# Two attention/feed-forward layers: the first attention's stack transfers merged, and the barrier ahead of the first feed-forward removed

**Profiler page.** One profiled execution on the slowest core, in us unless ns is written; L12 is line 12 of the kernel. 1 busy time (PEld: TensorE's weight loads), 2 busy tenths in 40 slices (PEclk: granted clock), 3 DMA queues, 4 the chain that ended last, 5 costly groups with the idle time before them and its releaser, 6 DMA issues.

```text
span 1268.8 us, 23147 instructions
## 1 busy us (share of the span) xinstructions
PE 998.9 (79%) x7533; PEld 834.8 (66%) x7572; DVE 679.4 (54%) x1655; ACT 494.1 (39%) x1062; POOL 411.8 (32%) x540
## 2 busy tenths in 40 slices
PE   3779999989886799999999668986970439979930
PEld 3557777777664688888888556654860438868820
DVE  4567677777743354444443456745870314446633
ACT  2145555555444333333332235434320125535510
POOL 5234344444423200000000356513446630034235
PEclk8789899999988799999999778878555659999975
DMA  6444343434330620000000166521012323346534
GB/s 211 127 132 125 119 142 123 140 123 142 118 115 3 250 90 1 1 1 0 0 1 1 43 157 144 135 52 30 1 47 103 104 96 117 117 124 194 177 110 128
DMA packets 105855, 121.93 MB, mean 96 GB/s; under 512 B 15558, under 2 KB 96972, under 8 KB 105676
## 3 DMA queue, kind: packets, MB, share of 16 engines
q1 hardware_dynamic: 88396, 93.84, 24.8%
q0 software_dynamic: 6144, 16.79, 4.3%
q10 hardware_dynamic: 11232, 10.23, 2.4%
HBM read 64.04 MB, written 56.10 MB: 95 GB/s over the span
## 4 chain that ended last, share of the span: by engine, by line
PE 52%; SPq 12%; DVE 9%; issue 8%; DMA 6%; another core or an unknown queue 5%; POOL 4%; ACT 3%; POOLq 0%; DVEq 0%; ACTq 0%
SPq L757 7%; PE bank L1457 5%; PE bank L1458 5%; PE bank L1459 5%; PE bank L1887 3%; SPq L766 3%; PE bank L1513 2%; PE bank L1515 2%; PE bank L1516 2%; PE bank L1889 2%; PE bank L1888 2%; DMA scr<-a_split 2%; PE bank L344 2%; POOL m_yg L1967 2%
## 5 line engine op out<-in xcount | busy, mean ns | idle before, releaser
L490 ACT ACTIVATE a_prob<-bank 128x512 f32<-128x512 f32 x192 | 104.3, 595 | 98.4 <-PE bank L323 98.3
L601 DVE TENSOR_REDUCE a_negm<-bank 128x2 f32<-128x512 f32 (+1 forms) x192 | 123.0, 682 | 33.3 <-PE bank L291 32.8
L1967 POOL DMA_INDIRECT m_yg<-sorted_out,m_rows x64 | 60.7, 949 | 170.5 <-DMA sorted_out<-m_y 122.9
L1457 PE MATMUL bank<-f_xF_hi,wff_hi 128*128 128x512 f32 x256 | 103.3, 403 | 1.4 <-DVE f_xF_lo L1420 1.4
L1458 PE MATMUL bank<-f_xF_lo,wff_hi 128*128 128x512 f32 x256 | 101.9, 398 | 0.0
L1459 PE MATMUL bank<-f_xF_hi,wff_lo 128*128 128x512 f32 x256 | 101.8, 398 | 0.0
L1480 DVE TENSOR_TENSOR f_hf<-bank,f_sg 128x512 f32<-128x512 f32 x64 | 44.2, 691 | 100.0 <-PE bank L1459 81.7
L1905 DVE TENSOR_TENSOR m_h<-bank,m_sg 128x176 f32<-128x176 f32 (+1 forms) x156 | 35.6, 270 | 110.2 <-ACT m_sg L1896 102.9
L704 POOL TENSOR_SCALAR_AFFINE_SELECT a_prob<-a_prob 128x1024 f32<-128x1024 f32 x64 | 68.4, 1092 | 50.7 <-ACT a_prob L490 50.3
L1472 ACT CAST f_h_hi<-f_hf 128x512 fp32r<-128x512 f32 x64 | 39.7, 620 | 96.3 <-DVE f_hf L1480 96.3
L1835 POOL DMA_INDIRECT sorted_in<-m_xn,m_rows x64 | 61.9, 967 | 31.3 <-issue 19.1
(11 more groups left out here) (246 smaller groups left out, 2983.4 us busy)
## 6 DMA issues: line engine op xcount, KB each, us to landing
scr<-a_split SPq DMA_DIRECT2D x64, 256.0 KB, 2.7
a_Q<-scr SPq DMA_DIRECT2D x192, 64.0 KB, 2.2
a_K<-scr SPq DMA_DIRECT2D x192, 64.0 KB, 2.2
m_xt<-sorted_in SPq DMA_DIRECT2D x78, 128.0 KB
sorted_out<-m_y ACTq DMA_DIRECT2D x78, 128.0 KB, 2.1
sorted_in<-f_zeros SPq DMA_DIRECT2D x12, 768.0 KB, 8.5
pair<-b_split SPq DMA_DIRECT2D x16, 256.0 KB, 3.1
out<-x_res SPq DMA_DIRECT2D x32, 128.0 KB
```

What stands on the lines that cost most here:

```text
L490: nc.scalar.activation(o, src, ACT.Exp, scale=float(HD) ** -0.5).then_inc(S.exps, 1)
L601: nc.vector.tensor_reduce(R.negm[:, p, j, heads[0]:heads[0] + n], ps[bank][:, :].rearrange("p (h k) -> p h k", h=n), axis=AX.X, op=ALU.max ...
L1457: pe.matmul(o[:, :], wh, xh, start=(c == 0), stop=False)
L1967: nc.gpsimd.indirect_dma_start(R.yg[:, t % 4, k, :], None, ys[g][:, :], bass.IndirectOffsetOnAxis(ap=R.rows[:, k, t:t + 1], axis=0)).then_ ...
```

**Timings so far.**

- median of 3 runs: 1263.7 us (1261.13 to 1355.55)
- profiled execution: 1270.57 us, its span 1268.8 us
- PE busy: 998.9 us, 79% of the span
- DVE busy: 679.4 us, 54%
- ACT busy: 494.1 us, 39%
- POOL busy: 411.8 us, 32%
- q1, the DMA queue of SP: 88396 packets, 93.84 MB

**Computes.**

```python
# x: (16, 256, 256)
q, k, v = h @ wq, h @ wk, h @ wv          # h = layernorm(x); 16 heads of 16
q, k = apply_rope(q), apply_rope(k)
scores = einsum('bqhd,bkhd->bhqk', q, k) / 4 + causal
x = x + (softmax(scores) @ v) @ wo
gate, up = split(layernorm(x) @ w_gate_up.T)   # 2 x 1024
x = x + (silu(gate) * up) @ w_down.T
```

**Modification.** It has two parts.

1. The DRAM scratch gets a third copy, [2 * P, 3, T]: for each row of Q it holds hi, lo, hi, for each row of K lo, hi, hi. `sp_out` writes three DMAs for each of Q and K instead of two. `sp_half` then lays a stack of four heads by one DMA of 48 partitions (192 KB): 4 DMAs a half instead of 12. The order of the parts in a stack changes, the sum is the same.
2. The barrier ahead of the feed-forward is gone, and with it the extra step. `first_ln`, the first block's normalization, its transposes and their splits stand in step 15. `pe_end`, `act_end`, `v_end`, `p_end` hold the end of sequence 15 mixed with the first two parts of block 0 (`begun` leaves them out of the block's own step). Block 0's transposes use bank 5 instead of 6. The attention's tiles are laid in another order in memory, so that what block 0 writes early isn't in use. The later barriers stay.

```diff
-        dram = [nc.dram_tensor(f"scr{b}{p}", [2, 2 * P, T], F32, kind="Internal").ap()
+        dram = [nc.dram_tensor(f"scr{b}{p}", [2 * P, 3, T], F32, kind="Internal").ap()
...
-                    pe.wait_ge(S.half0, s * 192 + 192)
+                    pe.wait_ge(S.half0, s * 64 + 64)
...
+            def last(t):
+                return isinstance(t, int) and t == NSEQ - 1
+            def pe_end(pe):
+                t, q, up = NSEQ, 1, after.layer["up"]
+                pe_av(pe, t - 1, q, 2)
+                pe_av(pe, t - 1, q, 3)
+                up(pe, 0)
+                pe_oN(pe, t - 1, 6, [0])
+                pe_oN(pe, t - 1, 7, [1])
+                pe.wait_ge(S.exps, NSEQ * U)
+                up(pe, 1)
+                pe_oT(pe, t - 1, 6)
+                pe_out(pe, t - 1, 6)
...
                 core(3)
+                if last(t):
+                    after.layer["xT"](pe, 0)
...
                 core(5)
+                if last(t):
+                    after.layer["xT"](pe, 1)
...
+                if last(t):
+                    after.layer["xn"](act)
                 exps(3)
+                if last(t):
+                    after.layer["xT_hi"](act, 0)
...
+                if last(t):
+                    after.layer["xT_hi"](act, 1)
+            def act_end(act):
+                silu, hi = after.layer["silu"], after.layer["h_hi"]
+                act_o(act, NSEQ - 1, 1)
+                silu(act, 0)
+                hi(act, 0)
+                act_oT(act, NSEQ - 1, 6)
+                silu(act, 1)
+                hi(act, 1)
...
                     v_m_half(dve, t, 1)
+                if last(t):
+                    first_ln(dve, "dve", layer, after.layer)
                 maxima(0)
...
                 maxima(3)
+                if last(t):
+                    after.layer["xT_lo"](dve, 0)
...
+                if last(t):
+                    after.layer["xT_lo"](dve, 1)
+            def v_end(dve):
+                h, lo = after.layer["h"], after.layer["h_lo"]
+                v_on(dve, NSEQ - 1, 6, [0])
+                v_on(dve, NSEQ - 1, 7, [1])
+                h(dve, 0)
+                lo(dve, 0)
+                v_oT(dve, NSEQ - 1, 6)
+                h(dve, 1)
+                lo(dve, 1)
+                v_res(dve, NSEQ - 1, 6)
...
                     p_causal(pool, t - 1, 1 - p, 3)
+                if last(t):
+                    first_ln(pool, "pool", layer, after.layer)
...
                 sp.wait_ge(S.qkT_lo, s * A.RB + b + 1)
-                n = A.NCH * T
-                for r in range(2):
-                    sp.dma_start((scrk if b else scrq)[p][r].rearrange("(c p) t -> p c t", p=P)[:, 0:A.NCH, :],
-                                 R.split[:, b, r, 0:n].bitcast(F32).rearrange("p (c t) -> p c t", t=T))\
-                        .then_inc((S.k_out if b else S.q_out), 16)
+                dst = (scrk if b else scrq)[p].rearrange("(c p) i t -> p c i t", p=P)
+                hi, lo = (R.split[:, b, r, :].bitcast(F32).rearrange("p (c t) -> p c t", t=T) for r in range(2))
+                if b:
+                    sp.dma_start(dst[:, :, 0, :], lo).then_inc(S.k_out, 16)
+                    sp.dma_start(dst[:, :, 1, :], hi).then_inc(S.k_out, 16)
+                    sp.dma_start(dst[:, :, 2, :], hi).then_inc(S.k_out, 16)
+                else:
+                    sp.dma_start(dst[:, :, 0, :], hi).then_inc(S.q_out, 16)
+                    sp.dma_start(dst[:, :, 1, :], lo).then_inc(S.q_out, 16)
+                    sp.dma_start(dst[:, :, 2, :], hi).then_inc(S.q_out, 16)
             def sp_half(sp, s, hf, p):
                 done = S.half1 if hf else S.half0
-                for stack, srcs, lay in ((R.Q, scrq, (0, 1, 0)), (R.K, scrk, (0, 0, 1))):
+                for stack, srcs in ((R.Q, scrq), (R.K, scrk)):
                     for v in range(2):
                         row0 = hf * P + v * 64
-                        for i, r in enumerate(lay):
-                            src = srcs[p][r, row0:row0 + 64, :].rearrange("(h d) t -> d h t", h=4)
-                            b0 = 64 * v + HD * i
-                            sp.dma_start(stack[b0:b0 + HD, p, 4 * hf:4 * hf + 4, :].bitcast(F32), src)\
-                                .then_inc(done, 16)
+                        src = srcs[p][row0:row0 + 64, :, :].rearrange("(h d) i t -> (d i) h t", h=4)
+                        sp.dma_start(stack[64 * v:64 * v + 48, p, 4 * hf:4 * hf + 4, :].bitcast(F32), src)\
+                            .then_inc(done, 16)
...
-                    sp.wait_ge(S.q_out, (t + 2) * 32 + 32)
-                    sp.wait_ge(S.k_out, (t + 2) * 32 + 32)
+                    sp.wait_ge(S.q_out, (t + 2) * 48 + 48)
+                    sp.wait_ge(S.k_out, (t + 2) * 48 + 48)
...
+            def p_end(pool):
+                p_causal(pool, NSEQ - 1, 1, 2)
+                p_causal(pool, NSEQ - 1, 1, 3)
...
-            for t in range(end, NSEQ + behind - 1):
+            for t in range(end, NSEQ):
                 step(eng, t, t % 2)
-            first_ln(eng, engine, layer, following)
-            step(eng, NSEQ + behind - 1, (behind - 1) % 2)
-        def feed_forward(region):
+            layer["end"][engine](eng)
...
+            def xT_bank(n):
+                return ps[5] if isinstance(n, int) and n == 0 else ps[6]
...
+                    if isinstance(n, int) and n == 1:
+                        pe.wait_ge(attn.residual, NSEQ)
...
+            def begun(n, m):
+                return isinstance(n, int) and n == 0 and m < 2
             def pe_step(pe, n, p):
                 for m in range(NM):
-                    if blk_live(n):
+                    if blk_live(n) and not begun(n, m):
                         pe_up(pe, n, p, m)
...
+                    else:
+                        pe.wait_ge(attn.o_sb, NSEQ * 2)
...
         RA = Names()
+        RA.split = ra("split", [P, 2, 2, NC * T], F32R)
         RA.xT_hi = ra("xT_hi", [P, 2, NC * T], F32R)
         RA.xT_lo = ra("xT_lo", [P, 2, NC * T], F32R)
         RA.rot = ra("rot", [P, 2, NT, E])
-        RA.rot2 = ra("rot2", [P, 2, NT, E])
-        RA.split = ra("split", [P, 2, 2, NC * T], F32R)
         RA.Q = ra("Q", [P, 2, 8, T], F32R)
         RA.K = ra("K", [P, 2, 8, T], F32R)
+        RA.rot2 = ra("rot2", [P, 2, NT, E])
...
-            run_attention(sp, A0, "sp", F0)
-            end_of_phase(sp, 1)
+            run_attention(sp, A0, "sp")
+            sp.wait_ge(setup.sum1, 2)
...
-            sp.wait_ge(setup.sum1, 2)
...
+            run_attention(pool, A0, "pool", t0=-2)
+            pool.wait_ge(A0["ln"].main_ps, A0["units"])
+            nc.gpsimd.memset(RF.zeros[:, :], 0.0).then_inc(setup.k_ones, 1)
+            pool.wait_ge(A0["ln"].residual, NSEQ)
...
-            run_attention(act, A0, "act", F0, t0=-2)
+            run_attention(act, A0, "act", t0=-2)
+            run_feed_forward(act, F0, "act", A1)
...
-            run_attention(dve, A0, "dve", F0, t0=-2)
-            end_of_phase(dve, 1)
+            run_attention(dve, A0, "dve", t0=-2)
             nc.vector.memset(rawo[0:64, E:4 * E], 0.0).then_inc(setup.sum1, 1)
             dve.drain().then_inc(setup.sum1, 1)
...
-            run_attention(pe, A0, "pe", F0, t0=-2)
+            run_attention(pe, A0, "pe", t0=-2)
+            run_feed_forward(pe, F0, "pe", A1)
```

More of the change, by code:

```diff
@@ L184, in plain, with attention @@
             eng.sem_inc(setup.tick, 1)
-        def attention(region):
+        def attention(region, after):
             A = Attn()
@@ L465, in act_qkT @@
                 if live(s - 1):
-                    act.wait_ge(S.k_out if b else S.q_out, s * 32)
+                    act.wait_ge(S.k_out if b else S.q_out, s * 48)
                 n = A.NCH * T
@@ L787, in sp_step0, with sp_end @@
                     sp_maxima(sp, t + 1, q, 0)
-            return dict(pe=pe_step0, act=act_step0,
-                        dve=v_step0, pool=p_step0,
-                        sp=sp_step0, ln=S, ln_tiles=NSEQ * NT, ln_smalls=NSEQ * 4,
-                        v_ln=v_ln, p_ln=p_ln, ahead=4, behind=1)
+            def p_end(pool):
+                p_causal(pool, NSEQ - 1, 1, 2)
+                p_causal(pool, NSEQ - 1, 1, 3)
+            def sp_end(sp):
+                pass
+            layer = dict(pe=pe_step0, act=act_step0, dve=v_step0, pool=p_step0, sp=sp_step0, ln=S, ln_tiles=NSEQ * NT,
+                         ln_smalls=NSEQ * 4, v_ln=v_ln, p_ln=p_ln, ahead=4, behind=1, units=NSEQ * U,
+                         end=dict(pe=pe_end, act=act_end, dve=v_end, pool=p_end, sp=sp_end))
+            return layer
         def attention_pairs(region):
@@ L1321, in first_ln, with run_attention @@
                 new["p_ln"](eng, 0)
-        def run_attention(eng, layer, engine, following, t0=None):
+        def run_attention(eng, layer, engine, t0=None):
             step, ahead, behind = layer[engine], layer["ahead"], layer["behind"]
@@ L1404, in act_xT @@
```

(39 more changed lines are left out.)

35 lines of the change are left out of this document (14 added, 21 removed).

**Effect.** The kernel now needs 4.2% less time.

The changed kernel takes 1213.51 us in the median against 1264.65 us for the kernel before on the same chip: ratio 0.9578, 95% interval 0.9542 to 0.9613. One slow execution of each (1355.55 us before, 3079.14 us after) counts in the medians and not in the ratio. Forecast were 1218.8 us and a range of 1204 to 1240. The profiled execution has a span of 1212.0 us against 1268.8, 56.8 us less.

A forecast was written before the change was run, and what follows sets the result against it. SyncE's full list of DMA issues was taken to bound the first attention. Reads and writes 28.4 us (31.4 less 3 for new waits) plus seam 16.5 make 44.9 us, giving 1218.8 us; range 1204 to 1240.

The forecast's parts named there:

- SP's list was the bound: First attention: SyncE's issuing sets the 21.5 us step; fewer, larger DMAs make its list 6.2 us shorter.
- What is late next: First attention's loop: data landing comes next, 6.3 us from first read issue, leaving 1 us of slack before TensorE.
- Eight steps of the loop: First attention, middle steps: the 1.08 us wait for the maxima DMA goes, 8 x 1.05 = 8.4 us gained.
- The first steps: First attention, first four steps: half clock and waits go, 12 us; earlier first maxima of sequence 0, 3 us more.
- The last steps: First attention, before step 15: 6.5 us from the two steps to 371.50, 1.5 us from the next.
- The seam: End of first attention into feed-forward: block 0's third part starts at 417.3 instead of 434.19, 16.9 us, taken as 16.5.
- The bytes: Rival, first attention: larger writes make half 0 land late, first part gains about 10 us; 1237 us, chance 0.20.
- The seam at half clock: Rival: the seam stays at 1.2 GHz and in ScalarE's way, gaining only 10 us; 1225 us, chance 0.12.
- the upper bounds (1205): Rival, faster than forecast: reads and writes gain 38 us and the seam 21 us; 1205 us, chance 0.05.
- nearly nothing: Rival: another chain of about 21.5 us holds the first attention's step, only the seam counts; 1247 us, chance 0.02.
- slower: Rival: landing of writes plus reads becomes the cycle, 3 us over in each of 15 steps; 1292 us, chance 0.03.
- The marks that I had named: Signs of being right: loop steps 20.4 to 20.7 us, no maxima wait, full clock, third part 18 us behind last exponentials.

The follow-up runs named there:

- the two other profiles: The changed kernel run again twice, unchanged, against the kernel before: 1213.79 us, ratio 0.9588, and 1211.62 us, ratio 0.9596.
- the seam alone: Only the second part of the change against the kernel before, with its scratch, writes and 12-DMA reads kept: 1249.36 us, ratio 0.9866.

**Why the prediction was right, step by step.**

*SP's list was the bound, and issues, not bytes, filled it.* Right, and shown: with equal bytes, 16 issues more a step cost 58 us. The rule of the Trainium skill ("DMA: Bandwidth & Descriptors", "Issuing engines are not separate DMA queues") that issuing is usually small relative to the DMA would make the 16 issues worth nothing. Of one DMA it holds here, 0.45 us of issue beside 2.2 us to landing; of the step it doesn't, since the issues stand one behind another in one list and the landings overlap.

*What is late next.* I gave the stacks 1 us of slack, from 6.3 us of landing. SP's reads of half 0 began at 209.38, and the longest landing among the reads of that step was 4.9 us, as in the whole loop (its line is shown above). The second of a pair is issued about 0.4 us behind 210.23, so it is in by 215.6, 6.2 us after the first issue, as forecast. The matmul of line 283 that wants it started at 217.55. SP started 8.2 us ahead of it instead of 7.3, and the slack is 2.0 us. So the 3 us that I took off for new waits were not called for.

*Eight steps of the loop, 8.4 us forecast, 10.1 measured.* The term that was mis-sized: I priced a step at the wait's own number, 1.05 us. Timelines of PE, the same piece of the step, before and then after:

```profile
237.27 0.38 PE L303 MATMUL bank<-ident,a_negm 128*8 128x128 f32 x2
...
239.41 0.50 PE L323 MATMUL bank<-a_Q,a_K 50*128 50x256 f32 x4 [1.08 <-DMA a_Q<-a_msplit]
```

```profile
217.33 0.38 PE L303 MATMUL bank<-ident,a_negm 128*8 128x128 f32 x2
...
218.20 0.40 PE L323 MATMUL bank<-a_Q,a_K 50*128 50x256 f32 x4
```

From line 303 to line 323 it is 2.14 us before and 0.87 after, 1.27 us, and 8 x 1.27 = 10.2. The wait is counted from the modelled end of the matmul ahead of it, which overlaps the next one when nothing waits: in the change the group of line 291 lasts from 217.86 to 218.36 by its row, and line 323 starts at 218.20, 0.16 us ahead of that. Start to start is the price of a stall, not the wait's row.

*The first steps.* 12 + 3 forecast, 13.5 + 2.2 measured. The half clock went, as worked out; the 15.7 in all scatter by some us, since sequence 4 started 2 us earlier and 4.5 later in the two other profiles.

*The last steps.* 6.5 + 1.5 = 8.0 forecast, 6.3 + 4.2 = 10.5 measured; 3.1 of the 10.5 us of waits for the maxima and the 3.1 for K stood in these three steps, and of both 0.6 us is left. Together the reads and writes gave 36.2 us against 28.4.

*The seam.* 16.5 forecast, 18.1 measured; 45.8 - 27.7 likewise with the seam alone. The sum was right by two errors that cancel in part. I gave step 15 2.0 us more for the normalizations; it got 3.4. Its last exponentials start at 365.77 and end 14.9 us after the step's start, where it was 11.5. The part that I had at nothing is the half clock there: where it stayed away, with three more writes, they end 13.4 us after the step's start, 2.0 more than before, as forecast. Behind them I forecast 15.6 us to the third part of block 0; it was 12.9 us. The chain of the changed kernel shows why:

```profile
366.55 0.39 PE bank L240
...
368.23 1.44 PE bank L344 x32
369.67 0.44 PE bank L1524
```

From 366.55 to 376.8 nothing but TensorE stands in it, at full clock: the projection, the sums over V, the first part of block 0, the transposes of the end. I had kept 2 us for a gap ahead of the sums over V with half clock behind it. That gap isn't there; it lies ahead of block 0's transposes, at 358 to 360, where TensorE waits for the normalization and this for the layer norm's chain on GpSimd (355.49 to 358.05). So the layer norm, which I had costed at nothing, does cost: 1.2 us of TensorE's waits at the seam are for f_xnF, and the half clock follows. The barrier, costed below 1 us, took 1.1. The rule of the Trainium skill ("TensorE: Matmul & The Clock Gate", Part 1) that the throttled state is the default and activity releases it gave one rival 1.2 GHz over the whole seam. The trace agrees that the clock fell behind a thin stretch, but the mean was 0.94 over the seam, with 0.50 in 362 to 364 and 1.00 again from 366 on; and it didn't fall at all behind the same stretch with three more writes.

*The rivals.* The bytes: not here, and extra writes show how far off they are. The seam at half clock, the upper bounds (1205), nearly nothing and slower: none. The upper bound of the first part, 38 us, was nearly reached (36.2); the forecast's own sum lay 8 us low there and 1.6 us low at the seam, 9.4 of the 54.3 us in all. The profiled execution, forecast at 1225.7, took 1213.8: 9.4 us from these terms, 2.5 from the untouched code. That the median is off by 5.3 us only is luck with the base: the profiled execution of before stood 6.9 us above its median, that of after 0.3.

*The marks that I had named.* No wait for a_Q<-a_msplit in the loop: so. PEclk 1.00 from the second step on: so, up to 360 us. Steps of 20.4 to 20.7 us: 20.1. SP's gaps of 5 us or more a step: 2.4 + 2.4 + 1.9 + 0.6 = 7.3 us of waiting. The third part 18 us behind the last exponentials: 12.9. (The sum of the text gives 15.6 there; the 18 of that line left out that step 15 itself gets longer.)

**What to carry to other kernels.**

Count the issues of a queue per step and add them up: when the sum comes near the step's length, fewer and larger DMAs are worth more than fewer bytes, and a redundant copy in DRAM can be the way to them. Price a stall from the start of one instruction to the start of the next, before and with nothing in the way, and add the half clock that follows it; both came on top of the wait's own row here. At a seam between phases most comes from what can be done ahead of it (11.4 to 13.8 of 18.1 us for the norm and its transposes), little from the barrier (1.1 us). Compare pieces of the program between equal cuts, since untouched code scattered by some 9 us, and look at the clock inside a piece before its length is put down to an edit.

**What the runs showed of the hardware.**

- The DMA engines' busy share rose from 0.43 at 133 GB/s to 0.65 at 169 GB/s in the loop, more than the bytes. It isn't the third copy: with the same copies and reads of 16 partitions it is 0.47 at 147 GB/s, at steps of 23.05 us:

```profile
180.29:341.65 161.36, 140.89 (x1500) 111.00 (x1512) 114.68 (x232) 83.41 (x161) 68.20 (x85) 0.98 0.47 147
```

- So the reads of 48 partitions and 192 KB keep the engines busy longer for each byte, and land later. DMA issues of the page, KB each and median us to landing, before 2.2 for 64 KB, after:

```profile
a_Q<-scr SPq DMA_DIRECT2D x64, 192.0 KB, 3.4
a_K<-scr SPq DMA_DIRECT2D x64, 192.0 KB, 4.3
```

  Why a byte costs more in this form, the runs don't say. A higher share alone did not slow the reads: at 0.85 and 231 GB/s, with three more writes, they landed in 2.9/4.0/5.1 us, against 2.9/4.0/4.9 at 0.65.
- Writes half as large again did not lengthen SP's wait for their landing (2.0 and 1.9 us).
- Clock: behind 2 us in which TensorE worked for 0.96 of them the granted clock was 0.72 and then 0.50 in the change (behind 0.60 of 2 us, in the variant without the first two parts, 0.50), and it was back at 1.00 in 366 to 368, 4 to 6 us after it had begun to fall. The same instructions with the same 0.96 us of work kept 1.00 in the kernel with three more writes, and in the one with one more the granted clock was 0.50 in three stretches of 2 us on end. So the thin stretch can bring the half clock and need not.
- The seam with the same instructions took 26.3, 27.6 to 27.9 and 28.6 to 28.7 us as the clock stayed, fell and fell for longer; without the wait that makes the stretch thin it took 25.1.
